# Another order for the score matmuls and the vector reductions in one attention stage

## The chip, the cores and the metric

The kernel runs on one core of one Trainium2 chip. The metric is the device time of one execution in microseconds (us); lower is better. Three runs of the kernel before were timed. A profile was taken of one execution of it.

## The reference

Two transformer blocks follow one another on x of shape (4, 1024, 512), with 16 heads of width 32 each. The change touches only the attention of the second block (no distance bias, no mask):

```
qkv = bitlinear(xn, w_qkv, b_qkv).reshape(B, T, 3, H, hd)
q, k, v = (qkv[:, :, i].transpose(0, 2, 1, 3) for i in range(3))
attn = softmax(einsum('bhqd,bhkd->bhqk', q, k) * hd ** (-0.5), axis=-1)
o = einsum('bhqk,bhkd->bhqd', attn, v).transpose(0, 2, 1, 3).reshape(B, T, D)
```

With 4 batches and 16 heads there are 64 heads in all, each with a 1024 x 1024 score matrix.

## The kernel before

Six stages run one after the other, with a barrier of all engines between two: the projections of block 0, its attention, its MLP, the projections of block 1, its attention (`stage_attention1`, lines 640 to 886), its MLP. Each stage writes out a program for every engine by hand, in a fixed order; an engine executes its list in order and waits on semaphores.

In `stage_attention1` the scores are computed twice, and with the opposite sign, so that a softmax maximum is a minimum here. `score(u)` computes a tile of 128 queries by 1024 keys (unit u; 8 units make a head, 512 units in all) into one of two PSUM buffers `s` (ring `ps_r`, two banks each), with two matmuls of 512 columns, g = 0 and g = 1. DVE's `minimum(u)` (line 804) reduces the whole tile to its row minimum, which also frees the buffer: `score(u)` has to wait for `minimum(u - 2)`. `score_turned(u, g)` (line 724) computes the transposed tile, 128 keys by 512 queries, with the minima as two more contraction rows, into one of three one-bank buffers `st` (ring `pst_r`). ACT's `exponential(u, g)` (line 790) takes it from there to SBUF and so frees it: each `st` waits for the exponential three places earlier. GpSimd adds pairs of the exponentials (`add_pair`, line 867), and TensorE multiplies by v (`times_v`, line 735) and sums the rows (`total`, line 743), both into the one bank `po`. DVE's `take_output` (line 817) copies `po` to `ov`, TensorE transposes that in `turn_output` (line 756, again into an `st` buffer), and DVE divides by the sums in `output` (lines 827 and 831). `minima_halves`, `turn_minima` (line 750) and `take_minima` (line 810) bring a head's minima into rows, which SyncE copies into the query buffer.

The unit of the written order is the window w. A window with both kinds of scores holds 4 units of `score` (8 matmuls) and 8 `score_turned`, of units that are 16 earlier, and after this group of 16 score matmuls TensorE executes: `turn_minima` in even w, `turn_output` in odd w; then 4 `times_v` (16 matmuls); then, in even w, 4 `total` (16 matmuls). There are 128 windows with `score` (w = 0 to 127) and 128 with `score_turned` (w = 4 to 131), so 124 have both. `take_output` stands in the odd windows from w = 7 on. Two windows make a head.

The order within the group of 16 comes from the tuple in `tensor_program` (line 762): with st for a `score_turned` and s for a `score` matmul it is st, s s, st, s s, st, st, st, s s, st, st, s s, st. DVE's list in a window is `minimum` of units 0 and 1, then `take_output` (odd w), then `minimum` of units 2 and 3, then `take_minima` (even w) or `output` (odd w).

Of the kernel before, what the change touches and what calls it, by code (L numbers as in the profile page):

```python
# [8 lines left out]
P = 128  # L9
B, L, D, H, F = 4, 1024, 512, 16, 2048  # L10
# [3 lines left out]
BLK = 512  # L14
# [622 lines left out]
def stage_attention1(K):  # L637
# [4 lines left out]
    nc, a, pe, dve, act, pool, sp = K.nc, K.a, K.pe, K.dve, K.act, K.pool, K.sp  # L642
    ROWS = 3 * HD
    NW, TAIL = N_TILES // 4, 7
    with Stage(K, "T1") as S:
# [10 lines left out]
        ps_r = S.ps_ring("s1", 2, [P, L])  # L656
        pst_r = S.ps_ring("st1", 3, [P, BLK])
        po = S.ps("po1", [P, 2 * QW])
        s_neg, s_score, s_min, s_mm, s_mt, s_mr, s_st, s_exp, s_two, s_pv, s_sum = (S.sem() for _ in range(11))
# [45 lines left out]
                store_group(g)  # L705
            og.done(sp)

        def score(u):
            n, t = divmod(u, LT)
            p, j = divmod(n, PAIR)  # L710
            qs, ks = qs_l.ready(pe, p), ks_l.ready(pe, p)
            ps = ps_r.take(pe, u, (s_min, u + 1))
            for g in range(L // BLK):
                op = nc.tensor.matmul(ps[:, g * BLK:(g + 1) * BLK], qs[0:ROWS, j, t * P:(t + 1) * P],  # L714
                                      ks[0:ROWS, j, g * BLK:(g + 1) * BLK], start=True, stop=True)
            op.then_inc(*s_score.up())

        def score_turned(u, g):
            n, kb = divmod(u, LT)
            p, j = divmod(n, PAIR)  # L720
            pe.wait_ge(s_row[n % 2], 32 * (n // 2 + 1))
            pe.wait_ge(s_neg, 1)
            ps = pst_r.take(pe, ("st", u, g), (s_exp, 2 * u + g + 1))
            nc.tensor.matmul(ps[:], ks_l.at[p][0][0:ROWS + 2, j, kb * P:(kb + 1) * P], qs_l.at[p][0][0:ROWS + 2, j, g * BLK:(g + 1) * BLK],  # L724
                             start=True, stop=True).then_inc(*s_st.up())

        def times_v(u):
            n, kb = divmod(u, LT)
            p, j = divmod(n, PAIR)
            v = v_l.ready(pe, p)  # L730
            pe.wait_ge(s_exp, 2 * u + 2)
            if kb == 0:
                pe.wait_ge(s_ov, n)
            for g in range(4):
                op = nc.tensor.matmul(po[g * HD:(g + 1) * HD, 0:QW], v[:, kb, j * HD:(j + 1) * HD],  # L735
                                      pT[n % 2][:, kb, g * QW:(g + 1) * QW], start=kb == 0, stop=kb == LT - 1)
            op.then_inc(*s_pv.up())

        def total(m):
            n, k = divmod(m, LT // 2)  # L740
            pe.wait_ge(s_two, m + 1)
            for g in range(4):
                op = nc.tensor.matmul(po[g * HD:(g + 1) * HD, QW:2 * QW], K.ones[:, 0:HD], two[m % 6][:, g * QW:(g + 1) * QW],
                                      start=k == 0, stop=k == LT // 2 - 1)
            op.then_inc(*s_sum.up())

        def turn_minima(n):
            ps = pst_r.take(pe, ("min", n), (s_mr, n + 1))
            pe.wait_ge(s_mm, n + 1)
            nc.tensor.transpose(ps[0:2 * LT, 0:P], mm[n % 2][:].bitcast(F32).rearrange("p a t -> p (a t)"), K.ident[:]).then_inc(*s_mt.up())  # L750

        def turn_output(n):
            ps = pst_r.take(pe, ("out", n), (s_out, n + 1))
            pe.wait_ge(s_ov, n + 1)
            for i in range(2 * QW // P):
                op = nc.tensor.transpose(ps[:, i * P:(i + 1) * P], ov[n % 2][:, i * P:(i + 1) * P], K.ident[:])
            op.then_inc(*s_turn.up())

        def tensor_program():
            n_turned = n_first = 0  # L760
            for w in range(NW + TAIL):
                for turned, first in ((1, 1), (1, 1), (3, 1), (2, 1), (1, 0)):
                    if 0 <= w - 4 < NW:
                        for _ in range(turned):
                            score_turned(*divmod(8 * (w - 4) + n_turned, 2))
                            n_turned = (n_turned + 1) % 8
                    if w < NW and first:
                        score(4 * w + n_first)
                        n_first = (n_first + 1) % 4
                n, odd = divmod(w - 2, 2)  # L770
                if not odd and 0 <= n < N_HEADS:
                    turn_minima(n)
                n, odd = divmod(w - 7, 2)
                if not odd and 0 <= n < N_HEADS:
                    turn_output(n)
                if 0 <= w - 5 < NW:
                    for i in range(4):
                        times_v(4 * (w - 5) + i)
                n, odd = divmod(w - 6, 2)
                if not odd and 0 <= n < N_HEADS:  # L780
                    for i in range(LT // 2):
                        total(n * LT // 2 + i)
# [16 lines left out]
        def minimum(u):  # L799
            n, t = divmod(u, LT)  # L800
            if t == 0 and n >= 2:
                dve.wait_ge(s_mm, n - 1)
            dve.wait_ge(s_score, u + 1)
            nc.vector.tensor_reduce(mn[n % 2][:, t:t + 1], ps_r.at[u][:], AX.X, ALU.min).then_inc(*s_min.up())  # L804

        def take_minima(n):
            if n >= 2:
                dve.wait_ge(s_row[n % 2], 32 * (n // 2))
            dve.wait_ge(s_mt, n + 1)
            nc.vector.tensor_copy(mr[n % 2][:], pst_r.at["min", n][0:2 * LT, 0:P]).then_inc(*s_mr.up())  # L810

        def take_output(n):
            dve.wait_ge(s_pv, (n + 1) * LT)
            dve.wait_ge(s_sum, (n + 1) * LT // 2)
            if n >= 2:
                dve.wait_ge(s_turn, n - 1)
            nc.vector.tensor_copy(ov[n % 2][:], po[:]).then_inc(*s_ov.up())

        def output(n):
            h = n % H  # L820
            buf = og.room(dve, n // GRP)
            ps = pst_r.at["out", n]
            dve.wait_ge(s_turn, n + 1)
            if n >= 2:
                dve.wait_ge(s_out, n - 1)
            sums = ps[:, 2 * P:4 * P].rearrange("p (i g d) -> p i g d", i=2, d=HD)[:, :, :, 0]
            nc.vector.reciprocal(rec[n % 2][:], sums).then_inc(*s_rec.up())
            dve.wait_ge(s_rec, n + 1)
            hc = slice(h % GRP * HD, (h % GRP + 1) * HD)
            for i in range(2):  # L830
                op = nc.vector.tensor_tensor(buf[:].rearrange("p (g i) d -> p i g d", i=2)[:, i, :, hc],
                                             ps[:, i * P:(i + 1) * P].rearrange("p (g d) -> p g d", d=HD),
                                             rec[n % 2][:, i, :].unsqueeze(2).to_broadcast([P, 4, HD]), ALU.mult)
            op.then_inc(*s_out.up())

        def vector_program():
            for w in range(NW + TAIL):
                if w < NW:
                    minimum(4 * w)
                    minimum(4 * w + 1)  # L840
                n, odd = divmod(w - 7, 2)
                if not odd and 0 <= n < N_HEADS:
                    take_output(n)
                if w < NW:
                    minimum(4 * w + 2)
                    minimum(4 * w + 3)
                n, odd = divmod(w - 2, 2)
                if not odd and 0 <= n < N_HEADS:
                    take_minima(n)
                n, odd = divmod(w - 7, 2)  # L850
                if not odd and 0 <= n < N_HEADS:
                    output(n)
# [28 lines left out]

        sync_program()
        tensor_program()
        vector_program()
        scalar_program()
        gpsimd_program()
# [1297 lines left out]
```

## Time and profile before

| | |
|---|---|
| median of 3 runs | 3898.07 us (3897.69 to 3903.24) |
| the profiled execution, its own time | 3903.24 us |
| its span in the trace | 3901.4 us |
| mean granted TensorE clock | 0.969 |
| TensorE matmul busy | 3660.0 us (94%) |
| DVE / ACT / GpSimd busy | 2507.2 / 2281.2 / 1664.6 us |

The profiled execution is the slowest of the three timed ones. Matmul records overlap, as matmuls are pipelined: a busy share of 94% does not say that TensorE starts a matmul as soon as it could. The distance between the starts of two matmuls says that.

### The profile page before, as it was taken

What the parts mean: (1) busy time and instruction counts of PE and PEld (TensorE: products, weight loads), DVE (VectorE), ACT (ScalarE), POOL (GpSimd) and SP (SyncE); (2) the same over time, 40 slices, a digit from 0 to 9 for tenths busy, and PEclk for the clock granted to TensorE, in tenths of its full rate; (3) what the DMA queues carried; (4) which work ended last, traced back from release to release, by engine and by line L of the source; (5) the groups of instructions that cost most, each with busy time, mean ns of one, the idle gap of its engine ahead of it and who ended that gap; (6) DMA issues with size and microseconds to landing.
All of it is one profiled execution on the core that took longest, in us unless ns stands there. A gap on an engine that the chain in (4) does not pass through costs nothing. (4 is left out here: it accounts for less than half of the span.)

```text
span 3901.4 us, 67975 instructions
## 1 busy us (share of the span) xinstructions
PE 3660.0 (94%) x25868; PEld 2448.9 (63%) x25924; DVE 2507.2 (64%) x4095; ACT 2281.2 (58%) x3963; POOL 1664.6 (43%) x1931
## 2 busy tenths in 40 slices
PE   8997999999999988699999995979999999995999
PEld 6885666666666666577888873546666666652555
DVE  4335888888888868434431116857777777765987
ACT  2225888888888866222222225835555555554988
POOL 0004555555555547100000006746666666663554
PEclk9998999999999999899999997979999999997999
DMA  5446333333323149444441116853333333414221
GB/s 189 184 162 157 63 69 64 69 64 69 64 62 63 39 153 329 145 146 157 162 130 54 54 42 216 308 125 76 76 69 73 79 69 70 82 32 136 77 82 50
DMA packets 309605, 419.91 MB, mean 108 GB/s; under 512 B 90473, under 2 KB 167789, under 8 KB 309275
## 3 DMA queue, kind: packets, MB, share of 16 engines
q1 hardware_dynamic: 309280, 415.56, 38.2%
q8 instruction: 207, 3.39, 0.4%
q14 instruction: 118, 0.96, 0.1%
HBM read 257.34 MB, written 157.32 MB: 106 GB/s over the span
## 5 line engine op out<-in xcount | busy, mean ns | idle before, releaser
L790 ACT ACTIVATE PT<-st 128x512 f32<-128x512 f32 x1024 | 544.6, 606 | 420.9 <-PE st L724 417.3
L628 POOL TENSOR_SCALAR biastile<-dist,ascale 128x1024 f32<-128x1024 f32 x512 | 573.7, 1121 | 499.6 <-DVE mn L583 485.9
L804 DVE TENSOR_REDUCE mn<-s 128x1 f32<-128x1024 f32 x512 | 596.4, 1216 | 273.5 <-PE s L714 273.5
L867 POOL TENSOR_TENSOR two<-PT 128x1024 f32<-128x1024 f32 x256 | 603.5, 2377 | 306.2 <-ACT PT L790 306.2
L583 DVE CUSTOM_DVE_ANT_0 Sn<-sp,biastile 128x1024 f32<-128x1024 f32 x512 | 624.0, 1219 | 145.4 <-PE sp L489 113.6
L555 ACT ACTIVATE Sn<-Sn,mn 128x1024 f32<-128x1024 f32 x512 | 587.5, 1147 | 19.2 <-DVE mn L583 19.2
L521 PEld LDWEIGHTS pt<-ident,Sn 128*128 128x128 f32 x4096 | 440.3, 141 | 210.7 <-issue 206.7
L521 PE MATMUL pt<-ident,Sn 128*128 128x128 f32 x4096 | 561.4, 280 | 0.7 <-ACT PT L545 0.3
L545 ACT ACTIVATE PT<-pt 128x512 f32<-128x512 f32 x640 | 368.9, 597 | 118.4 <-PE pt L521 118.4
L1329 ACT ACTIVATE gf<-pf,b1T 128x512 f32<-128x512 f32 x128 | 88.1, 688 | 540.3 <-PE pf L1274 526.2
L489 PE MATMUL sp<-KS,QS 97*128 97x512 f32 x1024 | 366.8, 440 | 21.3 <-DMA KS<-cpad 19.1
L724 PE MATMUL st<-QS,KS 98*128 98x512 f32 x1024 | 376.7, 426 | 1.3 <-ACT PT L790 1.2
L714 PE MATMUL s<-KS,QS 96*128 96x512 f32 x1024 | 353.5, 428 | 25.3 <-DMA KS<-s_khi 23.9
L1735 POOL MEMSET rcD<- 128x128 bf16 x2 | 0.3, 204 | 777.7 <-POOLq L131 777.7
L1420 DVE TENSOR_TENSOR gl<-gf,gh 128x512 fp32r<-128x512 f32 x128 | 88.6, 692 | 374.7 <-ACT gh L1333 372.2
L510 PE MATMUL po<-PT,Vp 128*32 128x256 f32 x4096 | 325.7, 391 | 0.0
L547 DVE COPY PT<-pt 128x512 f32<-128x512 f32 x384 | 265.4, 691 | 59.3 <-PE pt L521 59.3
L724 PEld LDWEIGHTS st<-QS,KS 98*128 98x128 f32 x1024 | 192.7, 188 | 146.4 <-ACT PT L790 65.3
L735 PE MATMUL po<-PT,Vp 128*32 128x256 f32 x4096 | 248.9, 384 | 0.0
L714 PEld LDWEIGHTS s<-KS,QS 96*128 96x128 f32 x1024 | 177.0, 193 | 99.0 <-DVE mn L804 51.3
L1285 PE MATMUL pacc<-w2h,gh 128*128 128x512 f32 x512 | 202.2, 395 | 1.5 <-DVE gl L1420 1.4
L1285 PE MATMUL pacc<-w2l,gh 128*128 128x512 f32 x512 | 202.3, 395 | 0.0
(257 smaller groups left out, 6090.6 us busy)
## 6 DMA issues: line engine op xcount, KB each, us to landing
QS<-s_qhi SPq DMA_DIRECT2D x128, 256.0 KB, 5.1
KS<-s_khi SPq DMA_DIRECT2D x128, 256.0 KB, 7.1
KS<-s_klo SPq DMA_DIRECT2D x64, 256.0 KB, 6.1
QS<-s_qlo SPq DMA_DIRECT2D x64, 256.0 KB, 6.9
Vp<-s_v SPq DMA_DIRECT2D x64, 256.0 KB, 7.8
s_o<-og SPq DMA_DIRECT2D x32, 512.0 KB, 4.1
xA<-in_x SPq DMA_DIRECT2D x8, 1024.0 KB, 5.8
s_qhi<-qstage SPq DMA_DIRECT2D x32, 256.0 KB, 2.0
```

What stands on the lines that cost most here:

```text
L489: op = nc.tensor.matmul(ps[:, g * BLK:(g + 1) * BLK], qs[0:rows_s, j, t * P:(t + 1) * P], ks[0:rows_s, j, g * BLK:(g + 1) * BLK], start=Tr ...
L521: op = nc.tensor.transpose(ps[:, i, :], sn[:, (g * HALF + i) * P:(g * HALF + i + 1) * P], K.ident[:])
L545: nc.scalar.activation(dst, src, ACT.Copy).then_inc(*s_cp_act.up())
L555: nc.scalar.activation(sn[:], sn[:], ACT.Exp, scale=-1.0, bias=mn[n % 3][:, t:t + 1], accum_out=sums[n % 5][:, t:t + 1]).then_inc(*s_exp.up())
L583: nc.vector.tensor_tensor_reduce(sn[:], sp_r.at[s][:], bt[s % 2][:], 1.0, 3.4e38, ALU.add, ALU.min, m).then_inc(*s_min.up())
L628: nc.gpsimd.tensor_scalar(bt[s % 2][:], dist[:, t, :], K.ascale[:, n % H:n % H + 1], 1.0, ALU.mult, ALU.mult).then_inc(*s_bias.up())
L714: op = nc.tensor.matmul(ps[:, g * BLK:(g + 1) * BLK], qs[0:ROWS, j, t * P:(t + 1) * P], ks[0:ROWS, j, g * BLK:(g + 1) * BLK], start=True, ...
L724: nc.tensor.matmul(ps[:], ks_l.at[p][0][0:ROWS + 2, j, kb * P:(kb + 1) * P], qs_l.at[p][0][0:ROWS + 2, j, g * BLK:(g + 1) * BLK], start=Tr ...
L790: nc.scalar.activation(pT[n % 2][:, kb, g * BLK:(g + 1) * BLK], pst_r.at["st", u, g][:], ACT.Exp, scale=-1.0).then_inc(*s_exp.up())
L804: nc.vector.tensor_reduce(mn[n % 2][:, t:t + 1], ps_r.at[u][:], AX.X, ALU.min).then_inc(*s_min.up())
L867: nc.gpsimd.tensor_tensor(two[m % 6][:], pT[n % 2][:, 2 * k, :], pT[n % 2][:, 2 * k + 1, :], ALU.add).then_inc(*s_two.up())
L1285: op = nc.tensor.matmul(pacc[t][:], x[:, t * P:(t + 1) * P], w[:, f, :], start=f == 0 and n == 0, stop=f == FC - 1 and n == 2)
```

## The change

`score` takes g and issues one matmul of 512 columns; each of the two now raises `s_score`, and `minimum(u)` waits for twice the count. The buffer is taken at g = 0 and found again at g = 1. In the group of 16 the two kinds alternate: st, s, st, s for units i = 0, 1, 2 and st, s, s, st for i = 3. In DVE's list `take_output` stands behind the first `minimum` of the window and no longer behind the second. Nothing else is changed: the number of matmuls, reductions, exponentials, copies and transfers is the same.

```diff
-        def score(u):
+        def score(u, g):
             n, t = divmod(u, LT)
             p, j = divmod(n, PAIR)
             qs, ks = qs_l.ready(pe, p), ks_l.ready(pe, p)
-            ps = ps_r.take(pe, u, (s_min, u + 1))
-            for g in range(L // BLK):
-                op = nc.tensor.matmul(ps[:, g * BLK:(g + 1) * BLK], qs[0:ROWS, j, t * P:(t + 1) * P],
-                                      ks[0:ROWS, j, g * BLK:(g + 1) * BLK], start=True, stop=True)
-            op.then_inc(*s_score.up())
+            ps = ps_r.take(pe, u, (s_min, u + 1)) if g == 0 else ps_r.at[u]
+            nc.tensor.matmul(ps[:, g * BLK:(g + 1) * BLK], qs[0:ROWS, j, t * P:(t + 1) * P],
+                             ks[0:ROWS, j, g * BLK:(g + 1) * BLK], start=True, stop=True).then_inc(*s_score.up())
...
         def tensor_program():
-            n_turned = n_first = 0
             for w in range(NW + TAIL):
-                for turned, first in ((1, 1), (1, 1), (3, 1), (2, 1), (1, 0)):
+                for i in range(4):
                     if 0 <= w - 4 < NW:
-                        for _ in range(turned):
-                            score_turned(*divmod(8 * (w - 4) + n_turned, 2))
-                            n_turned = (n_turned + 1) % 8
-                    if w < NW and first:
-                        score(4 * w + n_first)
-                        n_first = (n_first + 1) % 4
+                        score_turned(4 * (w - 4) + i, 0)
+                    if w < NW:
+                        score(4 * w + i, 0)
+                    if w < NW and i == 3:
+                        score(4 * w + i, 1)
+                    if 0 <= w - 4 < NW:
+                        score_turned(4 * (w - 4) + i, 1)
+                    if w < NW and i < 3:
+                        score(4 * w + i, 1)
...
-            dve.wait_ge(s_score, u + 1)
+            dve.wait_ge(s_score, 2 * (u + 1))
...
             for w in range(NW + TAIL):
                 if w < NW:
                     minimum(4 * w)
-                    minimum(4 * w + 1)
                 n, odd = divmod(w - 7, 2)
                 if not odd and 0 <= n < N_HEADS:
                     take_output(n)
                 if w < NW:
-                    minimum(4 * w + 2)
-                    minimum(4 * w + 3)
+                    for i in range(1, 4):
+                        minimum(4 * w + i)
```

## Rows read from the trace of the kernel before

**Rows 1.** The page: busy share of each engine, and the clock in 40 slices.

```profile
PE 3660.0 (94%) x25868; PEld 2448.9 (63%) x25924; DVE 2507.2 (64%) x4095; ACT 2281.2 (58%) x3963; POOL 1664.6 (43%) x1931
...
PEclk9998999999999999899999997979999999997999
```

**Rows 2.** Windows view: stretch, length, then busy us (instructions) of PE, PEld, DVE, ACT, POOL; clock, DMA share, GB/s.

```profile
2562.00:2581.00 19.00, 17.61 (x32) 7.92 (x32) 16.99 (x16) 0.00 (x0) 0.41 (x2) 0.50 0.98 185
...
2620.00:3480.00 860.00, 860.00 (x7770) 527.94 (x7769) 622.43 (x764) 499.20 (x939) 573.60 (x353) 1.00 0.34 70
```

**Rows 3.** Waits within the stage, 2561 to 3526 us: total us, times, longest.

```profile
PEld st L724 <- ACT PT L790: 65.3, 267, 0.7
...
PEld s L714 <- DVE mn L804: 51.3, 200, 1.2
...
PEld st L756 <- DVE ov L817: 1.4, 1, 1.4
```

**Rows 4.** Groups of instructions of the same stretch, by line and shape.

```profile
L804 DVE TENSOR_REDUCE mn<-s 128x1 f32<-128x1024 f32 x512 | 596.4, 1216 | 273.5 <-PE s L714 273.5
...
L817 DVE COPY ov<-po 128x512 f32<-128x512 f32 x64 | 43.5, 680 | 18.0 <-PE po L743 18.0
```

**Rows 5.** Timeline of an even window, PE: start us, length us, engine, line.

```profile
3006.08 0.50 PE L724 MATMUL st<-QS,KS 98*128 98x512 f32 x1
3006.42 0.64 PE L714 MATMUL s<-KS,QS 96*128 96x512 f32 x2
3006.89 0.40 PE L724 MATMUL st<-QS,KS 98*128 98x512 f32 x1
3007.12 0.63 PE L714 MATMUL s<-KS,QS 96*128 96x512 f32 x2
...
3010.38 0.27 PE L750 MATMUL st<-ident,mm 128*16 128x128 f32 x1
3010.58 0.42 PE L735 MATMUL po<-PT,Vp 128*32 128x256 f32 x4
```

**Rows 6.** The same window, PEld (weight loads, which carry TensorE's waits).

```profile
3008.44 0.30 PEld L714 LDWEIGHTS s<-KS,QS 96*128 96x128 f32 x2 [0.28 <-DVE mn L804]
...
3009.57 0.30 PEld L714 LDWEIGHTS s<-KS,QS 96*128 96x128 f32 x2 [0.16 <-DVE mn L804]
```

**Rows 7.** The same window, DVE and then ACT.

```profile
3007.16 4.62 DVE L804 TENSOR_REDUCE mn<-s 128x1 f32<-128x1024 f32 x4 [0.85 <-PE s L714]
...
3006.70 1.22 ACT L790 ACTIVATE PT<-st 128x512 f32<-128x512 f32 x2 [2.20 <-PE st L724]
3008.08 3.09 ACT L790 ACTIVATE PT<-st 128x512 f32<-128x512 f32 x6 [0.16 <-PE st L724]
```

**Rows 8.** Timeline of the odd window behind it, PE.

```profile
3014.18 0.50 PE L724 MATMUL st<-QS,KS 98*128 98x512 f32 x1
...
3018.15 0.40 PE L724 MATMUL st<-QS,KS 98*128 98x512 f32 x1
3018.39 0.60 PE L756 MATMUL st<-ident,ov 128*128 128x128 f32 x4
3018.92 1.93 PE L735 MATMUL po<-PT,Vp 128*32 128x256 f32 x32
3020.79 0.50 PE L724 MATMUL st<-QS,KS 98*128 98x512 f32 x1
```

**Rows 9.** The odd window, PEld.

```profile
3016.45 0.30 PEld L714 LDWEIGHTS s<-KS,QS 96*128 96x128 f32 x2 [0.21 <-DVE mn L804]
...
3017.59 0.30 PEld L714 LDWEIGHTS s<-KS,QS 96*128 96x128 f32 x2
```

**Rows 10.** The odd window, DVE.

```profile
3015.18 2.36 DVE L804 TENSOR_REDUCE mn<-s 128x1 f32<-128x1024 f32 x2 [3.21 <-PE s L714]
3017.45 0.68 DVE L817 COPY ov<-po 128x512 f32<-128x512 f32 x1
3018.05 2.34 DVE L804 TENSOR_REDUCE mn<-s 128x1 f32<-128x1024 f32 x2
```

## The prediction, made before the changed kernel was run

> **What bounds the kernel now.** I read the page first, for the shares. Matmul records cover 94% of the span and the clock stands high nearly everywhere [rows 1], so TensorE's order of work sets the time. The change touches one stage only, so next came the windows view of that stage: between 2620 and 3480 us the matmul records leave no gap (860.00 of 860.00 us) at a granted clock of 1.00, while DVE is busy 622.43 us, 72% [rows 2]. The overlapping records hide waits, so I went to the waits. TensorE's weight loads wait 65.3 us in 267 waits for ACT to free an `st` buffer and 51.3 us in 200 waits for DVE to free an `s` buffer [rows 3]. Totals do not say which of the two ends a group last. That has to be read from one window of each kind, in the timelines.
>
> The even window: the group starts at 3006.08 and the products with v start at 3010.58, 4.50 us later [rows 5]. The steps between matmul starts, where nothing waits: st to two s 0.34 us (the first matmul after a pause is recorded 0.50 us long, so it costs about 0.10 more); then two s take 0.47 and one st 0.23 [rows 5]. So a score matmul is one slot of 0.233 us. Without any wait the 16 slots take 0.34 + 15 x 0.233 = 3.83 us, and the minima's transpose behind them about 0.20 (3010.38 to 3010.58): 4.03 us. The group loses about 0.47 us to waits.
>
> Which wait ends last: the first reduction starts at 3007.16. Four take 4.62 us, so with 1.216 us for one [rows 4] they start (4.62 - 1.216) / 3 = 1.135 us apart [rows 7]. Unit 2's first weight load is at 3008.44, which is 1.28 us after the start of the first reduction; unit 3's is at 3009.57, and 3007.16 + 1.135 + 1.28 = 3009.575 [rows 6]. So both late units start exactly when DVE frees their buffer. Behind unit 3 there is no further wait: two s, one st, the transpose and then the products. The group's length in the even window is therefore
>
> start of first reduction (1.08) + 1.135 + 1.28 + about 1.0 for what stands behind unit 3's first matmul = 4.50 us.
>
> ACT's waits lie earlier in the group, and DVE's wait behind them takes up the time. The odd window has the same form: first reduction at 3015.18, unit 2 at 3016.45 (+1.27), unit 3 at 3017.59, and 3015.18 + 1.135 + 1.28 = 3017.595 [rows 9, 10]. Behind unit 3 come its other matmuls, the last st at 3018.15, the transposes at 3018.39, one slot later, and the products at 3018.92 [rows 8]. There the copy `take_output` stands after the second reduction, at 3017.45, and the next reduction starts 0.60 us later [rows 10]. It is behind the reduction that frees unit 3's buffer, so TensorE never feels it.
>
> **The change part by part.**
>
> *Alternating order.* No instruction is added or removed. The first reduction needs both halves of unit 0. Before, they are slots 2 and 3 of the group (st, s, s); after, slots 2 and 4 (st, s, st, s). Their last matmul starts one slot later: +0.23 us. The first reduction, and with it unit 2 and unit 3 (start of reduction + 1.28, + 1.135 + 1.28), move by the same 0.23 us. I take DVE not to be late for another reason: it waits for this matmul in both windows (0.85 and 3.21 us idle) [rows 7, 10]. Bounds: 0 below, if the second half were ready early enough; one slot of 0.23 plus a restart of 0.10 above. I take 0.23.
>
> *What the alternation removes.* The st matmuls come every second slot (0.47 us), and ACT starts an exponential every 0.48 us or so: the six of 3.09 us at about 0.60 each start (3.09 - 0.60) / 5 = 0.50 apart [rows 7]. ACT's waits on TensorE's side in the first half (before the third and later st) mostly vanish. But unit 3 cannot start before DVE's release, so the gained time is spent waiting in front of units 2 and 3. Value on the path: 0. The bound on the other side is the whole difference to 4.03 us, a gain of 0.47 us per window; it would need DVE not to be in the way, and the arithmetic above says that it is.
>
> *The copy one place forward.* In the odd window DVE's list becomes reduction 0, copy, reductions 1, 2, 3. Queued behind the copy is now the reduction that frees unit 3's buffer, and for it waits TensorE, with everything behind. The copy takes 0.60 us of DVE's time (start to start) [rows 10], so unit 3 moves by 0.60 beside the 0.23. The list: reduction 0 at 1.00 + 0.23 = 1.23 us after the group's start, copy at 2.37, reduction 1 at 2.97, unit 3 at 4.25 where it was 3.42. The last st, the transposes and the products follow with the same spacing, 0.83 us later: the exponential that frees the transposes' buffer ends earlier than that, so ACT's last wait disappears, but it cost nothing (transposes one slot behind the last st already). What the earlier copy could give is a shorter wait of the transposes for `ov`: that wait occurs once in the stage, 1.4 us [rows 3]. Value 0. Bounds of the copy's cost: 0.60 and its recorded length, 0.68 [rows 4]; below, 0 if the wait for DVE were shorter than I read. I take 0.60.
>
> DVE's own list ends 0.23 us later in the odd window than before (reductions 2 and 3 stay back to back, as unit 3's second half is ready by 4.99 and reduction 3 starts at 5.24), while the window is 0.83 us longer, so the next window's first reduction is not delayed. GpSimd's two additions per window, ACT's eight exponentials and the transfers get more time, not less.
>
> *The extra semaphore increments.* 512 more matmuls raise `s_score`. In the trace the slot behind an st (it raises a semaphore) is 0.23 us, and the pairs of s, of which only the second raises one, take 0.47 [rows 5]. So an increment costs nothing at this spacing: 0 us. The Trainium skill, page "TensorE: Matmul & The Clock Gate", section "The cost: per-tile semaphore tail", says that increments at the end of packed matmuls serialize at about 26 ns each; by that the change would cost an estimated 512 x 0.0263 = 13.5 us more, and the sum would be about 3977 us. The rows here speak against it for matmuls 0.233 us apart.
>
> **The sum.** Windows with both kinds: 124. Of these 62 are even: 62 x 0.23 = 14.4 us. Of the 62 odd ones w = 5 has no copy: 0.2 us; 61 have it: 61 x 0.83 = 50.6 us. Together 65 us. The first four windows and the last ones hold only one kind of matmul: the first are limited by DVE at a clock of 0.50 [rows 2] and keep their order; nothing changes there. On the profiled execution: 3903.24 + 65 = 3968 us; its own time is 5 us above the median, so on the median 3898.07 + 65 = 3963 us. The even window should grow from 8.09 us (3006.08 to 3014.18) to 8.3, the odd one from 6.61 (3014.18 to 3020.79) to 7.45 [rows 5, 8].
>
> **Rivals.**
>
> 1. *The copy is absorbed.* The wait for unit 3 in the odd window would not be the last one, or DVE would let the copy run beside the reductions; then only the slot counts: 124 x 0.23 = 29 us, 3927 us. Against it: unit 3 starts within 0.01 us of DVE's release in both windows [rows 6, 9]. Chance 0.06.
>
> 2. *Faster.* ACT's buffers set the pace and not DVE's: the 65.3 us of waits for ACT [rows 3] go, and the groups shrink toward 16 slots. The most is 124 x 0.47 = 58 us, 3840 us. It decides only if unit 3's buffer is free by 3.4 us after the group's start, so if the first reduction starts before 1.0 us; by the order of slots it cannot. Chance 0.03.
>
> 3. *A wash.* Part of the ACT waits is on the path after all, by some 0.3 to 0.5 us per window, and pays for slot and copy: within 8 us of 3898. Chance 0.03.
>
> 4. *The clock falls.* TensorE now pauses about 1 us in each odd group, and its granted clock could drop in the stage. At 0.50 the stage's opening had 32 matmuls in 19 us [rows 2]; every us of work at that level costs about one more. If a tenth of 860 us ran so, +86 us on top: 4049 us. Against it: only one seventh of the odd window is a pause. Chance 0.02.
>
> 5. *The increments are on the path.* The added increment of the first s would push each later matmul back. A slot behind an increment and a slot without one differ by under 0.01 us [rows 5], so with 512 of them 5 us at most by the rows, 3968 us; the page's figure named above would give 3977. Chance 0.02.
>
> My forecast has 0.84.
>
> **How the numbers follow.** The likeliest case gives 3963 us. Its own range: 0.12 to 0.33 us for the slot (124 windows: 15 to 41 us) and 0.45 to 0.68 for the copy (61 windows: 27 to 41), so 42 to 82 us, both ends together unlikely; the lower end is pushed out to 38 us toward rival 1. That gives 3936 to 3980 us. Measurements of this kernel tell 0.2% from no change (8 us). Slower: 0.84 + 0.06 + 0.02 + 0.02 = 0.94; same 0.03; faster 0.03.
>
> **What would show it.** In the trace after: the first reduction starts about 1.3 us after the group's first matmul; in the odd window the copy stands between reductions 0 and 1, and unit 3's weight load is about 4.25 us into the group, behind a wait for DVE of nearly a microsecond; the total of TensorE's waits for DVE in the stage rises from 51.3 us to well over 100, that for ACT falls from 65.3 to under 20; the windows measure 8.3 and 7.45 us; no other stage changes. I am wrong if unit 3 starts earlier than 1.28 us after reduction 1, or if the odd window is not longer than 7.0 us.

## The result and the profile after

The changed kernel takes 3962.82 us (median of 4 runs, 3960.73 to 3964.3) against 3899.94 us (4 runs of the kernel before, 3897.69 to 3903.24): a ratio of 1.0161, 95% interval 1.0143 to 1.0178. It is slower by 62.9 us; the prediction said 3963 us, from a loss of 65.

The profiled execution took 3961.7 us, with a span of 3959.9 us, 58.5 us more than the span before. First the waits in the stage of the changed kernel (total us, times, longest), which answer to [rows 3]. Lines moved a little: `score` is L713, `score_turned` L722.

```profile
DVE mn L804 <- PE s L713: 236.5, 73, 23.6
PEld s L713 <- DVE mn L804: 167.6, 260, 1.2
DVE mn L804 <- POOL mm L859: 100.3, 60, 1.7
...
PE s L713 <- DVE mn L804: 46.5, 128, 0.5
...
PEld st L722 <- ACT PT L790: 8.1, 21, 0.7
```

TensorE's waits for ACT fell from 65.3 to 8.1 us, as the prediction said, and its waits for DVE rose from 51.3 to 167.6 us on the weight loads, with 46.5 us on the matmuls beside them. The reader should not take the third row at its word. It puts DVE's wait before a head's first reduction down to GpSimd's `mm`, 100.3 us in 60 waits. But that reduction waits for the minima of the head before last (line 802), which GpSimd had done two windows (a median of 15.8 us) earlier, and for unit 0's scores. The next head's minima, for which it does not wait, raise the same semaphore 0.01 us before it starts, and the profile names the last rise. In the kernels below the label comes and goes, while this reduction starts 0.50 us behind the start of unit 0's second matmul in all of them.

Next the even window, PE: start us, length us. It answers to [rows 5].

```profile
3001.37 0.50 PE L722 MATMUL st<-QS,KS 98*128 98x512 f32 x1
3001.71 0.40 PE L713 MATMUL s<-KS,QS 96*128 96x512 f32 x1
3001.95 0.40 PE L722 MATMUL st<-QS,KS 98*128 98x512 f32 x1
3002.19 0.40 PE L713 MATMUL s<-KS,QS 96*128 96x512 f32 x1
...
3006.09 1.93 PE L733 MATMUL po<-PT,Vp 128*32 128x256 f32 x32
```

The reductions of that window on DVE, and then the two late units on PEld; these answer to [rows 6, 7].

```profile
3002.69 4.65 DVE L804 TENSOR_REDUCE mn<-s 128x1 f32<-128x1024 f32 x4 [1.68 <-POOL mm L859]
```

```profile
3003.97 0.19 PEld L713 LDWEIGHTS s<-KS,QS 96*128 96x128 f32 x1 [0.65 <-DVE mn L804]
...
3005.10 0.30 PEld L713 LDWEIGHTS s<-KS,QS 96*128 96x128 f32 x2 [0.36 <-DVE mn L804]
```

Unit 0's second matmul starts 0.82 us into the group, in slot 4, where before it was 0.58 us in. The first reduction follows at 1.32 us (1.08 before), and units 2 and 3 at 2.60 and 3.73 us (2.36 and 3.49), 1.28 and 1.27 us behind the start of the reduction that frees its buffer. The products start at 4.72 us instead of 4.50.

The odd window of the changed kernel: DVE, then PEld, for [rows 9, 10]. The group starts at 3009.68 and the next one at 3017.14.

```profile
3010.93 1.23 DVE L804 TENSOR_REDUCE mn<-s 128x1 f32<-128x1024 f32 x1 [3.41 <-PE s L713]
3012.08 0.68 DVE L817 COPY ov<-po 128x512 f32<-128x512 f32 x1
3012.68 3.48 DVE L804 TENSOR_REDUCE mn<-s 128x1 f32<-128x1024 f32 x3
```

```profile
3009.68 0.19 PEld L722 LDWEIGHTS st<-QS,KS 98*128 98x128 f32 x1 [0.41 <-issue]
...
3012.21 0.19 PEld L713 LDWEIGHTS s<-KS,QS 96*128 96x128 f32 x1 [0.58 <-DVE mn L804]
...
3013.94 0.30 PEld L713 LDWEIGHTS s<-KS,QS 96*128 96x128 f32 x2 [0.96 <-DVE mn L804]
...
3015.27 1.45 PEld L733 LDWEIGHTS po<-PT,Vp 128*32 128x32 f32 x32 [0.17 <-issue]
3017.14 0.19 PEld L722 LDWEIGHTS st<-QS,KS 98*128 98x128 f32 x1 [0.41 <-issue]
```

The copy sits between reductions 0 and 1 and takes 0.60 us from start to start. Unit 3 waits 0.96 us and starts 4.26 us into the group; before, it was 3.42. Over the windows w = 12 to 123 the median lengths are 8.31 us (even, 8.07 before) and 7.46 us (odd, 6.62 before). The clock did not move; this answers to the second of [rows 2].

```profile
2620.00:3540.00 920.00, 868.79 (x7762) 530.31 (x7761) 621.44 (x761) 498.99 (x934) 576.36 (x352) 1.00 0.32 66
```

The granted clock is 1.00, and now the matmul records show gaps too: 868.79 of 920.00 us.

### The profile page after: what moved, and what is told of

It reads as the page before. It is cut to its first block and busy times, and to the rows that moved or that the text cites. A ratio compares the mean times of both kernels' runs of the same rounds, so it can differ in the third digit from the quotient of the medians.

```text
span 3959.9 us, 68031 instructions
## 1 busy us (share of the span) xinstructions
PE 3671.7 (93%) x25924; PEld 2449.5 (62%) x25924; DVE 2510.9 (63%) x4095; ACT 2285.4 (58%) x3963; POOL 1672.8 (42%) x1931
## 5 line engine op out<-in xcount | busy, mean ns | idle before, releaser
L713 PE MATMUL s<-KS,QS 96*128 96x512 f32 x1024 | 418.5, 432 | 79.1 <-DVE mn L804 46.5
L722 PE MATMUL st<-QS,KS 98*128 98x512 f32 x1024 | 421.6, 413 | 1.5 <-ACT PT L790 1.2
L713 PEld LDWEIGHTS s<-KS,QS 96*128 96x128 f32 x1024 | 186.7, 193 | 215.4 <-DVE mn L804 167.6
L722 PEld LDWEIGHTS st<-QS,KS 98*128 98x128 f32 x1024 | 194.4, 190 | 94.6 <-issue 51.9
```

## The experiments

All ratios are to the kernel before, run on the same chip. Window lengths are medians over the same windows, even and then odd; before they are 8.07 and 6.62 us.

**The two parts alone, the increments, and the late pair without alternation.**

Alternation alone is the changed kernel with DVE's list as before:

```diff
                 if w < NW:
                     minimum(4 * w)
+                    minimum(4 * w + 1)
...
                     take_output(n)
                 if w < NW:
-                    for i in range(1, 4):
-                        minimum(4 * w + i)
+                    minimum(4 * w + 2)
+                    minimum(4 * w + 3)
```

> The alternating order alone; the copy take_output stays behind the second reduction. Slot-and-copy theory: unit 0's second half one slot (0.23 us) later in each of 124 windows, 0.23 x 124 = 29 us, so 3929 us; even windows 8.31 us, odd windows 6.85 us. Rival 'alternation itself costs' (each change between the two kinds of matmul costs time): most of the 63 us is here, 3950 us or more, and matmuls without a wait start more than 0.24 us apart. Rival 'copy absorbed': the whole 63 us is here.

Measured: 3927.75 us (5 runs) against 3898.84, ratio 1.0074 (1.0062 to 1.0087), +28.9 us. Windows 8.33 and 6.86 us. Matmuls without a wait start 0.23 to 0.24 us apart, as before.

The copy alone is the kernel before with only DVE's list changed:

```diff
                     minimum(4 * w)
-                    minimum(4 * w + 1)
...
                     take_output(n)
                 if w < NW:
-                    minimum(4 * w + 2)
-                    minimum(4 * w + 3)
+                    for i in range(1, 4):
+                        minimum(4 * w + i)
```

> The kernel before with the copy behind the first reduction, nothing else. Slot-and-copy theory: 61 odd windows longer by the copy's 0.60 us, 37 us, so 3936 us; odd windows 7.22 us, even windows 8.08 us as before. Rival 'copy absorbed': 3899 us, odd windows 6.62 us.

Measured: 3932.95 us (4 runs) against 3898.84, ratio 1.0090 (1.0076 to 1.0104), +34.1 us. Windows 8.08 and 7.21 us. One odd window of it, DVE and then PEld:

```profile
3008.07 1.23 DVE L804 TENSOR_REDUCE mn<-s 128x1 f32<-128x1024 f32 x1 [3.20 <-PE s L714]
3009.21 0.68 DVE L817 COPY ov<-po 128x512 f32<-128x512 f32 x1
3009.81 3.47 DVE L804 TENSOR_REDUCE mn<-s 128x1 f32<-128x1024 f32 x3
```

```profile
3009.35 0.30 PEld L714 LDWEIGHTS s<-KS,QS 96*128 96x128 f32 x2 [0.21 <-DVE mn L804]
...
3011.08 0.30 PEld L714 LDWEIGHTS s<-KS,QS 96*128 96x128 f32 x2 [0.69 <-DVE mn L804]
```

Unit 2 is where it was, 1.28 us behind reduction 0 (3008.07). Unit 3 is 1.27 us behind reduction 1 (3009.81), and that is 0.60 us later than the copy was (3009.21). 28.9 + 34.1 = 63.0 us, and the whole loss is 62.9; each part is known to about 5 us. The windows add up more finely: the odd one grows by 0.24 us with the alternation and by 0.59 with the copy, and by 0.84 with both. No third part is left.

The increments alone:

```diff
-            op.then_inc(*s_score.up())
+                op.then_inc(*s_score.up())
...
-            dve.wait_ge(s_score, u + 1)
+            dve.wait_ge(s_score, 2 * (u + 1))
```

> The kernel before with the semaphore raised after both matmuls of a unit (512 increments more), order as before. Slot-and-copy theory: no difference, 3899 us, both window lengths as before. Rival 'increments are on the path': 5 to 13 us more, 3904 to 3912 us.

Measured: 3897.74 us (11 runs) against 3898.84, ratio 0.9999 (0.9990 to 1.0007). Windows 8.08 and 6.62 us. Unit 0's second matmul starts 0.58 us into the group in both kernels, though the one ahead of it now raises the semaphore too. An increment on a matmul 0.23 us ahead of the next costs nothing that can be seen: the upper end of the interval, 0.07%, is 2.7 us. The Trainium skill, page "TensorE: Matmul & The Clock Gate", section "The cost: per-tile semaphore tail", gives a serialized tail of about 26 ns for an increment, which would make an estimated 13.5 us of 512 increments. Of the four that a window gets, those of units 1 and 2 have a wait for DVE behind them that would hide them; the other two would make an estimated 2 x 124 x 0.0263 = 6.5 us, which lies above the interval too. The page's figure is for packed matmuls that end together, which these do not.

The late pair changes only the order tuple of the kernel before:

```diff
-                for turned, first in ((1, 1), (1, 1), (3, 1), (2, 1), (1, 0)):
+                for turned, first in ((2, 1), (0, 1), (3, 1), (2, 1), (1, 0)):
```

> The kernel before with the group's order st st, s s, s s, st st st, s s, st st, s s, st: no alternation, one increment per unit, copy as before, but unit 0's second half is in slot 4 as in the changed kernel. Slot-and-copy theory: the same 0.23 us per window as alternation alone, 3929 us. Rival 'alternation itself costs': no loss, 3899 us, as nothing alternates more than before.

Measured: 3926.27 us (5 runs) against 3898.84, ratio 1.0069 (1.0055 to 1.0083), +27.4 us. Windows 8.31 and 6.85 us, the same as alternation alone. PE and DVE of an even window of it:

```profile
3000.38 0.73 PE L724 MATMUL st<-QS,KS 98*128 98x512 f32 x2
3000.95 1.09 PE L714 MATMUL s<-KS,QS 96*128 96x512 f32 x4
```

```profile
3001.69 4.61 DVE L804 TENSOR_REDUCE mn<-s 128x1 f32<-128x1024 f32 x4 [1.08 <-PE s L714]
```

Here nothing alternates, and the first reduction is again 1.31 us into the group. This is the run that separates "the slot of unit 0's last matmul" from "alternation costs": the loss belongs to the slot. TensorE's waits for ACT are down to 8.5 us in this run as well, so an alternating order is not the only one that takes them away.

**Undoing the losses one by one, with the alternation kept.**

The copy first is the changed kernel with `take_output` ahead of all four reductions:

```diff
-                if w < NW:
-                    minimum(4 * w)
                 n, odd = divmod(w - 7, 2)
                 if not odd and 0 <= n < N_HEADS:
                     take_output(n)
                 if w < NW:
-                    for i in range(1, 4):
+                    for i in range(4):
                         minimum(4 * w + i)
```

> The changed kernel with the copy ahead of the first reduction, where DVE waits for TensorE anyway (3.2 us before the odd window's first reduction). Slot-and-copy theory: the copy costs nothing there and only the slot is left, 3929 us; odd windows 6.85 us. Rival 'any place before unit 1's reduction costs the copy': 3963 us. If the copy ends after the first reduction could start, up to 0.1 us per odd window more, 3935 us.

Measured: 3928.39 us (5 runs) against 3900.43, ratio 1.0070 (1.0058 to 1.0083), +28.0 us. Windows 8.32 and 6.85 us. DVE in an odd window of it:

```profile
3010.44 0.69 DVE L817 COPY ov<-po 128x512 f32<-128x512 f32 x1 [2.39 <-PE po L741]
3011.49 4.64 DVE L804 TENSOR_REDUCE mn<-s 128x1 f32<-128x1024 f32 x4 [0.36 <-PE s L713]
```

The copy ends 0.36 us before the first reduction can start; it costs nothing there. The same 0.60 us of DVE costs nothing behind the second reduction (the kernel before), nothing in front of the first (here), and 34 us between the two.

The first pair together keeps the rest alternating, in addition to the copy first:

```diff
-                    if w < NW and i == 3:
+                    if w < NW and i in (0, 3):
                         score(4 * w + i, 1)
...
-                    if w < NW and i < 3:
+                    if w < NW and i in (1, 2):
                         score(4 * w + i, 1)
```

> As the one with the copy first, and unit 0's two halves kept in slots 2 and 3, all the rest alternating as in the changed kernel. Slot-and-copy theory: both losses are gone, 3899 us, windows 8.08 and 6.62 us. Rival 'alternation itself costs': still 10 us or more above, as 12 of the 16 matmuls alternate.

Measured: 3902.31 us (11 runs) against 3900.43, ratio 1.0007 (0.9998 to 1.0015). Windows 8.09 and 6.65 us. Moving one matmul one slot forward gives back the 28 us. What is left, 0.03 us in the odd window, comes from reduction 1: unit 1's second matmul now starts 1.74 us into the group instead of 1.27, and the reduction starts 0.43 us behind it, 0.02 us later than reduction 0 would let it. TensorE's waits for ACT are 30.9 us in this run and 65.8 in the next one, which has the same copy and the old order, and the even windows take 8.09 us in both: this is the run that shows those waits to be worth nothing.

The copy first in the kernel before, its group untouched:

> The kernel before with the copy ahead of the first reduction and nothing else. Slot-and-copy theory: the copy was behind the deciding reduction and is now in DVE's idle time, so no difference, 3899 us. If the copy delays the first reduction, up to 0.1 us per odd window, 3905 us.

The edit is the same as for the copy first, on the list of the kernel before. Measured: 3901.02 us (11 runs) against 3900.43, ratio 0.9998 (0.9989 to 1.0007), windows 8.09 and 6.62 us. No difference.

**Can the wait for DVE be filled?** The products of half a window go between the halves of the group, with the copy first:

```diff
-                for turned, first in ((1, 1), (1, 1), (3, 1), (2, 1), (1, 0)):
+                for k, (turned, first) in enumerate(((1, 1), (1, 1), (2, 0), (1, 1), (2, 1), (1, 0))):
+                    if k == 3 and 0 <= w - 5 < NW:
+                        times_v(4 * (w - 5))
+                        times_v(4 * (w - 5) + 1)
...
-                    for i in range(4):
+                    for i in range(2, 4):
                         times_v(4 * (w - 5) + i)
```

> The kernel before with the copy first, and two of the four times_v of a window put between the first and second half of the group of scores, to fill the waits for DVE. Slot-and-copy theory: a group loses about 0.47 us to waits, which 8 products (0.9 us) cover; changing from score matmuls to products and back once more costs 0.15 to 0.3 us; so 0.17 to 0.32 us less per window, 21 to 40 us less, 3860 to 3878 us. Rival 'waits of ACT and DVE come back elsewhere in the window': no gain, 3895 to 3905 us.

Measured: 3891.55 us (9 runs) against 3900.43, ratio 0.9978 (0.9968 to 0.9988): 9 us faster, where 21 to 40 were expected. Windows 7.98 and 6.58 us. PE around the inserted products, where each of the 8 matmuls leaves two records:

```profile
3006.99 0.63 PE L724 MATMUL st<-QS,KS 98*128 98x512 f32 x2
3007.55 1.07 PE L735 MATMUL po<-PT,Vp 128*32 128x256 f32 x16
3008.55 0.50 PE L724 MATMUL st<-QS,KS 98*128 98x512 f32 x1
```

The waits of the same kernel's stage and, behind them, two weight loads of one window (PEld), the first st behind the inserted products and the transposes:

```profile
PEld po L735 <- issue: 69.9, 253, 0.4
PEld st L724 <- ACT PT L793: 58.3, 136, 0.7
```

```profile
3008.55 0.19 PEld L724 LDWEIGHTS st<-QS,KS 98*128 98x128 f32 x1 [0.41 <-ACT PT L793]
...
3010.44 0.45 PEld L756 LDWEIGHTS st<-ident,ov 128*128 128x128 f32 x4 [0.19 <-ACT PT L793]
```

The end of that group on PE:

```profile
3010.29 0.40 PE L724 MATMUL st<-QS,KS 98*128 98x512 f32 x1
3010.54 0.60 PE L756 MATMUL st<-ident,ov 128*128 128x128 f32 x4
```

Pauses before products for no cause that the profile shows ("issue") have grown to 69.9 us, from 30.3 us in the kernel before. The 58.3 us put down to ACT are not its old waits come back: 52.3 of them are the 0.41 us in front of the first st behind the inserted products, 127 times, and the first st of nearly every group (126 times) has the same 0.41 us behind its products, there put down to "issue" (the changed kernel's lines above show it). The last st before the products starts at 3007.22, so the next score matmul would have started at 3007.455. It starts at 3008.55 and, after the pause, costs its usual 0.10 more: 1.20 us for 8 products, which take 8 x 0.109 = 0.87 us by the spacing of a full block (the changed kernel's 16 start between 3006.09 and 3007.84). The excursion costs 0.33 us, a little above what was expected.

What could be filled was less than 0.47 us a window. In the kernel before with the copy first, the last st of a group starts 4.06 us into it in even windows and 3.98 us in odd ones; without any wait it would be 0.34 + 14 x 0.233 = 3.60 us. So 0.46 and 0.38 us were there, 0.13 and 0.05 are left behind the excursion, and the windows became 0.11 and 0.04 us shorter, which is 9 us in 62 of each. The weight load of the transposes now waits 0.19 us for an exponential in both kinds of window, but the transposes start 0.24 us behind the last st, one slot, as they did before (3018.15 and 3018.39): that wait costs nothing.

The Trainium skill, page "TensorEngine Tiling (Array Packing)", section "Key Properties", says that changing the tiling mode drains TensorE. The 0.33 us agrees in kind: the products use 32 columns of the array at a time, the scores 128. No run here separates the change of mode from the other reasons for a pause.

The last pair of runs moves `turn_minima` and `turn_output` to the end of the window, once on the kernel with products between and once on the kernel before with the copy first:

```diff
-                n, odd = divmod(w - 2, 2)
-                if not odd and 0 <= n < N_HEADS:
-                    turn_minima(n)
-                n, odd = divmod(w - 7, 2)
-                if not odd and 0 <= n < N_HEADS:
-                    turn_output(n)
                 if 0 <= w - 5 < NW:
...
                         total(n * LT // 2 + i)
+                n, odd = divmod(w - 2, 2)
+                if not odd and 0 <= n < N_HEADS:
+                    turn_minima(n)
+                n, odd = divmod(w - 7, 2)
+                if not odd and 0 <= n < N_HEADS:
+                    turn_output(n)
```

> As the one with two times_v between the halves of the group, and turn_minima and turn_output moved from in front of the remaining products to the end of the window. In that kernel the transposes wait 0.19 us for the sixth exponential of the window. If that wait is what kept the gain small, 0.10 to 0.19 us less per window, 12 to 24 us less than with products between alone, 3868 to 3880 us. Rival: the cost is the change to products and back itself (0.3 us per excursion), and the transposes only swap places: 3889 to 3894 us, no gain over it.

Measured: 3880.33 us (5 runs) against 3897.73, ratio 0.9953 (0.9940 to 0.9965), 17.4 us faster. Windows 7.88 and 6.54 us.

> The kernel before with the copy first and turn_minima and turn_output at the end of the window; all products stay behind the group. Slot-and-copy theory: DVE's release of unit 3's buffer ends the group as before, the exponentials' wait in front of the odd window's transposes cost nothing, so no difference: 3895 to 3903 us. Rival 'the transposes' wait for ACT is on the path': 0.17 us x 62 odd windows, 10 us less, 3889 us.

Measured: 3898.89 us (11 runs) against 3897.73, ratio 1.0001 (0.9992 to 1.0010). No difference, as expected, but not for the reason expected: the windows are 7.99 and 6.73 us, where those of the kernel before with the copy first are 8.09 and 6.62. The even window gains 0.10 us, the odd one loses 0.11, and the two cancel. The turn from an even to an odd window, PE and then DVE:

```profile
3010.25 0.28 PE L750 MATMUL st<-ident,mm 128*16 128x128 f32 x1
3010.28 0.48 PE L724 MATMUL st<-QS,KS 98*128 98x512 f32 x1
```

```profile
3010.63 0.28 DVE L810 COPY mr<-st 16x128 f32<-16x128 f32 x1 [2.67 <-PE st L750]
3010.84 0.67 DVE L817 COPY ov<-po 128x512 f32<-128x512 f32 x1
3011.44 4.59 DVE L804 TENSOR_REDUCE mn<-s 128x1 f32<-128x1024 f32 x4
```

The gain: the products of an even window start 0.33 us behind the last st, where with the transpose between them it was 0.44, and at the window's end the transpose holds up the next group by only 0.03 us. The loss: `take_minima`, the last operation of the even window in DVE's list, now waits 2.67 us for that transpose; the copy and the first reduction queue behind it, and the reduction starts 1.16 us into the odd group instead of 1.00. DVE's release ends this group, so its last st starts 0.14 us later. With products between the scores the reduction is just as late, but the buffers are free before TensorE comes back from the products (the weight load of unit 3 starts 1.80 us behind reduction 1, where without them it is 1.26), and there the lateness costs nothing.

By the two ratios the move is worth 0.0025 of the time, 10 us, where products lie between the scores, and by the windows 0.10 and 0.04 us, 9 us; 12 to 24 us were expected, for taking away ACT's wait. That wait was not the cause. The even window gains the same 0.10 us with and without products between, and without them its transpose had 0.3 us of waits for ACT in the whole stage. Of the two answers written down before, that the gain would come from ACT's wait or that there would be none, neither holds: it comes from where the transposes stand. At 3880.33 us this version beats both kernels.

## Why the prediction was right

**What bounds the group.** The text said that unit 3 starts when DVE frees its buffer, so that the group's length is the start of the first reduction plus 1.135 + 1.28 + what follows. In every kernel with the products behind the group, units 2 and 3 stand 1.25 to 1.28 us behind their reductions. The prediction named as a sign of being wrong that unit 3 starts earlier than 1.28 us after reduction 1; it starts 1.27 us after it, in the changed kernel and already in the kernel before. The sum of the two terms was right to 0.01 us (1.14 + 1.27 for 1.135 + 1.28), the split was not. The late pair and the first pair together moved the first reduction alone, later and back again, and the time followed.

**One slot.** Priced at 0.23 us a window, 29 us. Alternation alone measured +28.9 us, the late pair +27.4 us. The even window came out at 8.31 us, where 8.3 was said.

**The waits for ACT that go.** Priced at nothing. They fell from 65.3 to 8.1 us and no window became shorter. The largest sum of TensorE's waits lay there and not at DVE, and it was worth nothing: the time was spent waiting in front of units 2 and 3 instead. The reason given for their fall, that the st come every second slot, is only part of it: the late pair has 8.5 us of them with no alternation, and with the first pair together 30.9 us stay although the rest alternates.

**The copy.** Priced at 0.60 us in 61 windows, 37 us. The copy alone measured +34.1 us (30 to 41 by the interval), and 0.59 us in the odd window. The odd window of the changed kernel was said to be 7.45 us and is 7.46; unit 3 at 4.25 us and is at 4.26.

**The rivals.** "The copy is absorbed" falls with the copy alone. "Faster" and "a wash" fall with the waits above: the price of ACT's waits on the path is zero as long as DVE ends the group. "The clock falls": it stayed at 1.00. "The increments are on the path": 0.9999.

**The other stages.** They were said not to change. From the first to the last reduction of the stage the two profiles have 926.6 and 991.6 us, 65.0 us more, which is the sum; but the spans differ by 58.5 us only. The rest of the program, whose instructions are the same, took 6.5 us less in that execution. That is about the spread between executions (5.5 us in the runs of before), so the agreement of the median with the forecast to 0.2 us is partly luck; the agreement of the window lengths is not.

## What to carry to other kernels

When an engine waits for two others in turn, the sum of its waits for each does not say which is worth removing: find the wait behind which no other comes, and follow the chain that feeds it back to its first link, here the last matmul of unit 0. Removing the earlier waits only lengthens the last one. An operation that nobody waits for should not stand in front of one that somebody does; the same 0.6 us copy was free in front of all reductions and behind the deciding one, and cost 34 us between. And an unchanged total does not show that a change did nothing: with the transposes at the end of the window a gain of 0.10 us in one kind of window and a loss of 0.11 in the other gave a ratio of 1.0001.

## What the runs showed of the hardware that I had not expected

- A detour of 8 small products (32 columns of the array each) into a row of score matmuls of the full width costs about 0.33 us beyond the products' own time, which takes up most of a wait of 0.46 or 0.38 us. I had allowed 0.15 to 0.3.
- A transpose of 16 columns between the scores and the products puts the products 0.44 us behind the last score matmul instead of 0.33; directly ahead of the next group's scores it holds them up by 0.03 us.
- The profile's name for who ended a wait can change with no change in the cause: DVE's wait before a head's first reduction is put down to GpSimd for 100.3 us in the changed kernel and to TensorE in the kernel before, while the reduction starts 0.50 us behind the start of unit 0's last matmul in both. In the same way the 0.41 us in front of the first st behind products is put down to "issue" in one kernel and to ACT in another.
